# Bias rows and selectors zero-padded to 128 partitions, and two transposes moved one bank forward, in a two-stage fp32 kernel

### Which function is being tuned?

```python
x = x + layernorm(attn(layernorm(x)))      # stage one: 8192 rows of 512
x = x + layernorm(ffn(layernorm(x)))       # stage two

def attn(x):                               # gated linear recurrence over 2048 steps
    xh = x @ w_in + b_in                   # 512 -> 1024
    ...                                    # gates, complex scan -> h_m
    return h_m @ w_out + b_out             # 1024 -> 512; b_out is a bias row

def ffn(x):
    shared = (silu(x @ sw1 + sb1) * (x @ sw3 + sb3)) @ sw2 + sb2
    # each row goes to 2 of 8 experts, fixed by its number
    out = sum of (gelu(x @ w1[e] + b1[e]) @ w2[e] + b2[e]) over the two / 2
    return (shared + out) / 2
```

### What was edited?

`bout`, `ones_row`, `brow` and `bsel` get 128 partitions instead of 2 or 6. GpSimd sets them to zero once at the start of each stage, and the real rows are written into the first 2 or 6 partitions after that. So the bias matmuls contract over 128 partitions. In stage two, transposes 2 of the next tile stand behind output bank 0 instead of 1, and transposes 3 behind bank 1 instead of 2.

```diff
-        bout = sb("bout", [2, D], F32R)
+        bout = sb("bout", [P, D], F32R)
-        ones_row = sb("ones_row", [2, P], F32R)
+        ones_row = sb("ones_row", [P, P], F32R)
...
         def _(pool):
             pool.memset(neg_half[:], -0.5).then_inc(pool_consts, 1)
+            pool.memset(ones_row[:].bitcast(F32), 0.0).then_inc(pads_zeroed, 1)
+            pool.memset(bout[:].bitcast(F32), 0.0).then_inc(pads_zeroed, 1)
...
-            dve.tensor_copy(ones_row[:], ones[0:2, 0:P]).then_inc(dve_consts, 1)
+            dve.wait_ge(pads_zeroed, 2)
+            dve.tensor_copy(ones_row[0:2], ones[0:2, 0:P]).then_inc(dve_consts, 1)
...
-            link(dve.scalar_tensor_tensor(bout[:], bout_hi[:].bitcast(F32), low_row[:, 0:1], bout_raw[:],
+            link(dve.scalar_tensor_tensor(bout[0:2], bout_hi[:].bitcast(F32), low_row[:, 0:1], bout_raw[:],
...
-        brow = sb("brow", [6, D], F32R)
+        brow = sb("brow", [P, D], F32R)
-        bsel = sb("bsel", [6, P], F32R)
+        bsel = sb("bsel", [P, P], F32R)
...
+            pool.memset(bsel[:].bitcast(F32), 0.0).then_inc(pads_zeroed, 1)
+            pool.memset(brow[:].bitcast(F32), 0.0).then_inc(pads_zeroed, 1)
             pool.wait_ge(shared.y_stats, G * NT)
...
-                output(m, q, par, UN - 1, (0, 1))
+                output(m, q, par, UN - 1, (0,))
                 if not is_last(m):
                     transposes(m + 1, (2,))
-                output(m, q, par, UN - 1, (2,))
+                output(m, q, par, UN - 1, (1,))
                 if not is_last(m):
                     transposes(m + 1, (3,))
-                output(m, q, par, UN - 1, (3,))
+                output(m, q, par, UN - 1, (2, 3))
...
             act.wait_ge(consts_loaded, 16 * 7)
-            act.activation(bsel[:], bsel_raw[:], ACT.Copy).then_inc(bsel_done, 1)
+            act.wait_ge(pads_zeroed, 2)
+            act.activation(bsel[0:6], bsel_raw[:], ACT.Copy).then_inc(bsel_done, 1)
...
-                dve.scalar_tensor_tensor(brow[:], brow_hi[:].bitcast(F32), low_rows[:, 0:1], brow_raw,
+                if isinstance(q, int) and q == 0:
+                    dve.wait_ge(pads_zeroed, 2)
+                dve.scalar_tensor_tensor(brow[0:6], brow_hi[:].bitcast(F32), low_rows[:, 0:1], brow_raw,
```

More of the change, by code:

```diff
@@ L185, in phase_a @@
         pool_consts = sem("pool_consts")
+        pads_zeroed = sem("pads_zeroed")
         dve_consts = sem("dve_consts")
@@ L932, in phase_b @@
         brow_loaded = shared.brow_loaded
+        pads_zeroed = sem("f_pads_zeroed")
         bsel_done = sem("f_bsel_done")
```

### What did one profiled run look like?

The page is one execution under the profiler, slowest core; times in us unless marked ns, Lnnn a source line. Parts: engine busy times, 40 slices in busy tenths (PEclk is TensorE's granted clock), DMA queues, the critical chain, the costliest instruction groups (busy, mean ns, idle before and its releaser), DMA issues.

```text
span 3076.1 us, 32061 instructions
## 1 busy us (share of the span) xinstructions
PE 2883.6 (94%) x11136; PEld 2067.3 (67%) x11136; DVE 1594.5 (52%) x2365; ACT 1231.2 (40%) x1858; POOL 303.5 (10%) x549
## 2 busy tenths in 40 slices
PE   5898988898999959999999999999999999999998
PEld 4455554554555525877877877877877877877877
DVE  4999999999999994323223222223123223123122
ACT  6656666666655644223123122222122132123122
POOL 0111111111111111001001001001001001001000
PEclk8999999999999988999999999999999999999999
DMA  3011111111111113110010010011010010010000
GB/s 117 14 42 47 64 54 41 41 41 41 41 41 41 41 42 134 45 55 28 1 55 28 1 52 32 1 48 35 1 48 22 14 48 21 14 45 16 23 14 14
DMA packets 57897, 115.79 MB, mean 38 GB/s; under 512 B 3946, under 2 KB 4080, under 8 KB 57492
## 3 DMA queue, kind: packets, MB, share of 16 engines
q1 hardware_dynamic: 57748, 113.96, 10.7%
HBM read 80.40 MB, written 33.55 MB: 37 GB/s over the span
## 4 chain that ended last, share of the span: by engine, by line
PE 59%; ACT 1%; DVE 0%; issue 0%; POOL 0%; POOLq 0%; DVEq 0%; ACTq 0%
PE psum L1143 12%; PE psum L1144 11%; PE psum L1145 11%; PE psum L1195 8%; PE psum L1197 8%; PE psum L1196 8%; PE psum L1194 1%; PE psum L1137 1%; DVE xt_lo L1342 0%; ACT xt_hi L1237 0%; POOL y_sc L1092 0%; POOL y_sc L1094 0%; DVE y_bn L1380 0%; DVE hid_lo L1365 0%; ACT psum L1304 0%
## 5 line engine op out<-in xcount | busy, mean ns | idle before, releaser
L1365 DVE TENSOR_TENSOR hid_lo<-psum,hid_hi 128x512 fp32r<-128x512 f32 x256 | 177.1, 692 | 610.6 <-ACT hid_hi L1283 610.6
L467 PE MATMUL psum<-wout,h 128*128 128x512 f32 x1024 | 487.4, 631 | 0.0
L1358 DVE SCALAR_TENSOR_TENSOR psum<-psum,b_s,xn 128x512 f32<-128x512 f32 x128 | 97.1, 759 | 710.1 <-PE psum L1145 710.1
L1143 PE MATMUL psum<-xt_hi,sw_hi 128*128 128x512 f32 x1024 | 406.1, 397 | 0.0
L1144 PE MATMUL psum<-xt_lo,sw_hi 128*128 128x512 f32 x1024 | 405.6, 396 | 0.0
L1145 PE MATMUL psum<-xt_hi,sw_lo 128*128 128x512 f32 x1024 | 405.4, 396 | 0.0
L467 PEld LDWEIGHTS psum<-wout,h 128*128 128x128 f32 x1024 | 201.0, 202 | 251.6 <-issue 251.6
L1283 ACT ACTIVATE hid_hi<-psum 128x512 fp32r<-128x512 f32 x256 | 153.4, 599 | 383.5 <-DVE psum L1358 372.6
L450 PE MATMUL psum<-xt_hi,w_hi 128*128 128x512 f32 x512 | 231.0, 451 | 32.0 <-DVE xt_lo L671 17.5
L1257 ACT ACTIVATE xn<-psum,b_s 128x512 f32<-128x512 f32 x128 | 88.3, 690 | 426.1 <-PE psum L1145 426.0
L1266 ACT ACTIVATE psum<-psum,b_r 128x512 f32<-128x512 f32 x128 | 84.5, 660 | 358.9 <-PE psum L1145 358.5
(11 more groups left out here) (143 smaller groups left out, 4785.8 us busy)
## 6 DMA issues: line engine op xcount, KB each, us to landing
rows<-in_x SPq DMA_DIRECT2D x32, 1024.0 KB, 5.4
stage<-in_w SPq DMA_DIRECT2D x72, 256.0 KB, 3.1
x_rows<-rows SPq DMA_DIRECT2D x16, 1024.0 KB, 4.3
rows<-x_rows SPq DMA_DIRECT2D x16, 1024.0 KB, 5.6
out_rows<-rows SPq DMA_DIRECT2D x16, 1024.0 KB, 4.2
stage<-in_sw SPq DMA_DIRECT2D x24, 256.0 KB, 3.4
h<-in_w_in SPq DMA_DIRECT2D x1, 2048.0 KB, 10.1
wout<-in_w_out SPq DMA_DIRECT2D x1, 2048.0 KB, 12.2
```

The source lines that it names most:

```text
L467: mm = pe.matmul(bank, h[:, k // KC, k % KC, j * P:(j + 1) * P], wout[:, k], start=False, stop=(k == HC - 1))
L1143: pe.matmul(bank, w_hi[:, kc, at], xt_hi[:, kc], start=(kc == 0), stop=False)
L1365: dve.tensor_tensor(hid_lo[:, k % 2], bank, hid_hi[:, k % 2].bitcast(F32), ALU.subtract).then_inc(hid_lo_done, 1)
```

### How long did it take before?

| what | value |
|---|---|
| time, median of 3 runs (lowest, highest) | 3074.2 us (3073.75, 3078.18) |
| the profiled execution | 3076.1 us span |
| TensorE matmul busy | 2883.6 us (94%) |
| VectorE, ScalarE, GpSimd busy | 1594.5, 1231.2, 303.5 us |
| stage one, 120 to 1160 us: TensorE, VectorE busy | 925.47, 993.07 of 1040 us |
| stage two, 1300 to 2950 us: TensorE, VectorE busy | 1635.14, 434.13 of 1650 us |
| TensorE granted clock, the same two stretches | 0.94, 1.00 |
| bias matmuls L465 (2 partitions), L1194 (6 partitions) | x64 each, mean 559 and 528 ns |
| other fp32r matmuls of 512 columns, L1143 to L1145 | mean 394 to 397 ns |
| TensorE waits before L465 for VectorE's h | 95.6 us, 16 times, longest 24.5 |
| TensorE waits at L1143 for VectorE's xt_lo | 12.4 us, 15 times, longest 1.2 |
| TensorE waits before the first L1194 for hid_lo | 4.67 us |

### What was predicted before the run?

Stage two was taken as bound by TensorE, stage one as having TensorE wait for a busy VectorE. Sum: 3074.2 - 25 - 10 - 1 + 1 = 3039 us, range 3032 to 3048.

### Faster or slower?

Change in run time: -1.5%.

| | before | after |
|---|---|---|
| time, median of 4 runs (lowest to highest) | 3074.92 us (3073.75 to 3078.18) | 3027.28 us (3025.47 to 3028.82) |
| profiled span | 3076.1 us | 3026.9 us |
| ratio after / before, 95% interval | | 0.9846 (0.9832 to 0.986) |
| first matmul of stage two | 1189.38 us | 1182.31 us |
| stage two, first bias matmul to the next tile's, undisturbed tiles | 116.29 us | 114.03 us |

A forecast was written before the change was run, and what follows sets the result against it.

The forecast's parts named there:

- The strongest counter-case of the forecast: Stage two: entering a new accumulation bank breaks the rhythm, bias gain nil; if transposes stall too, 3075 us; 0.03 within 0.2%.
- Stage two's biases: Stage two's bias matmuls, padded to 128 partitions, join the ordinary rhythm: 0.39 us x 64 banks = 25 us gained.
- The transposes: End of each stage-two tile: transposes 3, copy and subtraction run one bank earlier, 0.69 x 15 = 10 us gained.
- The memsets at the start of stage two: Two GpSimd memsets ahead of ScalarE's selector copy, where TensorE already waits 4.7 us for hid_lo: 1 us cost.
- Stage one: Stage one's padded biases: TensorE waits there for VectorE's h, so only the last tile's four banks count, 1 us gained.
- The clock: Granted clock: the prediction named no such effect and gave it no term in its sum.

### Why the forecast of 3039 us was too high

**The main cause of the gain is the height of the bias matmuls.** With everything else of the change in place and only the bias matmuls back on 2 and 6 of the 128 partitions, the kernel took 3063.8 us instead of 3027.3: 36.5 of the 47.6 us gained. A bias matmul on 6 partitions among neighbours on 128 breaks the overlap of weight loads: its load waits 0.37 us and the next one 0.25, and the four matmuls of a bank take 1.32 instead of 0.92 us. It isn't a matter of very few rows: with 64 partitions it was again 1.32 us, and 3061.1 us in all. Heights between 64 and 128, and short matmuls among equally short ones, were not tried. The strongest counter-case of the forecast, that entering a new accumulation bank breaks the rhythm, is ruled out by the same runs: the banks begin as before, and on 128 partitions the rhythm holds.

**Stage two's biases, 25 us forecast: right.** The step counted 0.39 us for each of 64 banks. Padding stage two alone shortened its tiles by 1.58 us, 16 x 1.58 = 25.3 us.

**The transposes, 10 us forecast: right.** The step was that the last copy and subtraction of a tile's end start one bank (0.69 us) earlier, 15 times, and about 0.2 us of wait stays. The new order of the transposes alone brought 10.2 us, 0.67 us per tile, and the start of the next tile is now 0.18 us later than it could be (0.41 us after the last output matmul, 0.23 being the rhythm).

**The memsets at the start of stage two, 1 us of cost forecast: right.** From the first matmul of stage two to its first bias matmul it is 11.10 us instead of 10.37, 0.7 us more.

**Stage one, 1 us forecast: wrong, 7.1 us measured.** This is the step that failed. It said that VectorE bounds stage one (993 of 1040 us busy) and TensorE waits 95.6 us for its h, so that only the last tile's four banks count. Padding stage one alone brought 7.5 us and let stage two begin 7.4 us earlier. The step took a busy share for a bound. VectorE was idle 47 of those 1040 us (41 after the change, in the same stretch), and part of that idle time ends with something TensorE does: ScalarE's last xt_hi copy, and the roots it computes behind it in its own order, wait for transposes 3, which stand behind output bank 0. VectorE's wait for the roots fell from 4.1 to 1.6 us, that for the sines, computed behind the roots, from 9.7 to 8.2, and that for TensorE to have read h from 1.4 to nothing: 5.4 of the 7.1 us. (In the five profiles with narrow biases in all of stage one these waits are 2.8 to 4.3, 9.4 to 9.7 and 0.5 to 1.4 us, in the two with full ones 1.6, 8.2 to 8.3 and nothing.) The profile showed these waits before the change. Most of TensorE's saving was nevertheless lost, as the step meant: the output banks, with transposes 3 between them, took 448.5 us before and 424.4 after, summed over fourteen tiles (24.1 us), and 19.4 us came back as a longer wait for ScalarE's xh (14.4 to 33.8 us), where ScalarE in turn waits for VectorE (7.7 to 48.2 us). With bank 0 alone padded, ahead of transposes 3, stage two began 2.9 us earlier, so that bank isn't the whole of it: padding the other three as well took a further 1.7 us off the wait for the roots and 1.2 off that for the sines. How their saving gets there, through the order of ScalarE's work, is argued and not shown.

**The clock, put at nothing without a reason: about 4 us, and 4.5 more in some executions.** With 7.1 us for stage one in place of 1, the sum would have been 3033 us, still inside the stated range; this term takes it to 3029, outside like the measured 3027.3. At the start of stage two TensorE waits 5 us for hid_lo and the granted clock falls to 1.2 GHz. All six kernels with 6- or 64-partition biases in stage two, each profiled once, stayed there long (2.1 to 2.3 us from bank to bank, first tile 120.7 to 121.8 us); the two with full-height biases came back within the first banks (in the kernel after 1.84 and 1.71 us, then 1.17; first tile 115.9 and 116.2 us). Against the narrow kernel of the same buffers and order this is 5.5 us, less 1.6 for the rhythm: 3.9 us. The Trainium skill, "TensorE: Matmul & The Clock Gate", Part 1, says that the gate sets the clock by how busy the array has been. By that rule, the trace agrees: where the matmuls stood without gaps after the wait, 2.4 GHz was back 3.1 and 4.1 us after the first bias matmul, and with the gaps of the narrow ones after 10.5 to 13.4 us. That it is the gaps, and not the height itself, isn't shown. In the middle of stage two one tile of the kernel before also fell to half clock after a wait of 1.74 us at its first bias (4.5 us), as one did in two other kernels with narrow biases and the old order (4.5 and 3.0 us). None did in the single profiles of the padded ones and of those with the new order. As it doesn't come in every execution, one profile each doesn't settle what removes it.

The terms together, measured: 25.3 + 10.2 + 7.1 + 3.9 + 4.5 - 0.7 = 50.3 us, against 49.2 between the two profiled spans; the profiled execution of the kernel before was the slowest of its four and holds the half-clock tile, so the 49.2 is more than the 47.6 of the medians.

The Trainium skill bears on the height in two places of the same page. In its Part 3, "What overlaps and what doesn't", it says that a weight load overlaps with matmuls in flight only when the row group differs; earlier in the same part it also lets a load into the background weight buffer go ahead. This case's trace disagrees with the "only": loads on all 128 partitions run under matmuls on the same 128 (the bias load at 2909.99 us of the kernel after starts with the matmul before it), and those of 6 or 64 rows don't. Its table "Why this matters for your kernels" says that a single matmul with K=32 takes the time of one with K=128. Among neighbours of full height that isn't so here for 6 and 64 rows: each added 0.63 us (1.32 less three times 0.23) where a full one added 0.23. The measurement decides.

### What carries over to other kernels?

A short matmul in a stream of full-height ones cost more here than a full one (0.63 against 0.23 us): look at the weight-load rows for idle time before it and before its successor, and pad both operands with zeros, to all 128 partitions; 64 were no use. What it costs is read from the distance between starts, from bank to bank, not from the record's length.

A busy share of 95% (993 of 1040 us) on one engine doesn't make the savings of another worthless: before putting them at nil, follow what ends each of its remaining waits, through the order of the engines between. And where TensorE restarts after a wait, look at the granted clock of the first windows: the same padding gave 1.6 us in a steady tile and 5.5 us in the tile behind the 5 us wait.

### What did the runs show of the hardware that was not expected?

- Bias matmuls of 6 and 64 partitions cost the same: 1.32 us for the four matmuls of a bank, with idle times of 0.36 and 0.24 us before the two weight loads (0.37 and 0.25 with 6), against 0.92 us on 128.
- After the wait of about 5 us at the start of stage two the granted clock was 1.2 GHz for another 10.5 to 13.4 us from the first bias matmul on with narrow bias matmuls (six profiles), and for 3.1 and 4.1 us with full ones (two profiles).
- In stage one, where a bank's other 16 matmul instructions have no load running far ahead (0.24 us idle before each), a full-height bias still gave back about as much per bank as in stage two: 7.49 us became 7.10 in the third bank of a tile and mostly 6.78 in the second, 0.43 on average over all banks of fourteen tiles.
